# Causal attention: projections beside earlier attention, operands loaded per four batches, value products as four column tiles

## The chip, the cores and the metric

One core of one Trainium2 chip runs the whole program. The metric is device microseconds of one execution; the kernel before was run three times. Its profile is of one further execution, recorded by the hardware.

## The reference, cut to what matters

The program is one transformer block on x of 16 batches, 128 rows (tokens) and 256 columns. It does, in order: a masked attention over the 256 columns with 16 heads of 8 (`cond`), a causal attention over the 128 tokens with 16 query heads of 16 that share 4 key and value heads (`attn`), a residual addition, a small single-head masked attention (`cond2`), and a routed feed-forward layer with 64 experts. The change touches the causal attention and the end of the one ahead of it:

```python
q = einsum('bse,hed->bhsd', x, Wq) + bq        # 16 heads, d = 16
kg = einsum('bse,ged->bgsd', x, Wk) + bk       # 4 groups
vg = einsum('bse,ged->bgsd', x, Wv) + bv
k, v = repeat(kg, 4, axis=1), repeat(vg, 4, axis=1)
scores = einsum('bhqd,bhkd->bhqk', q, k) / sqrt(d)
scores = where(causal, -inf, scores)
out = einsum('bhqk,bhkd->bhqd', softmax(scores), v)
x = x + out
```

Here x is the output of the masked attention, in the program the tile `y_t`.

## The kernel before, in words

The program has one instruction stream for each engine, with semaphores between them, all written by hand; no planner orders anything. Every wait stands in its engine's queue, and what follows it in that queue waits too. SP issues most DMAs, POOL and ACT some.

*Masked attention* (PE lines 687 to 832) goes over batches b = -2 to 15 in eight units u each. While batch b's transposed scores are made (`keyed`), exponentiated (`weigh` on ACT) and multiplied by the values (`attend`, line 778, eight products per call, four column groups of 32 columns), the scores of a later batch are made (`score`, line 716) and their row maxima found on DVE (`largest`, line 1427). The maxima go, split in three bf16 parts, as extra rows into the operand, so that the second product already holds score minus maximum. While b is at most 10, `project_ahead` (line 690) projects a later pair of batches into PSUM bank 6, and ACT, DVE and POOL split the result into bf16 parts. SP clears the experts' rows and loads and stores operand pieces.

*Projection of the quads* (PE lines 838 to 855) comes when the last batch is normalised. For each of four quads (four batches), three fp32 projections m = 0, 1, 2 (two query halves; keys and values) go to banks 0 to 2; ACT copies each with its bias to `qa32` (lines 1260, 1263); DVE casts it to a bf16 first part (line 1479), POOL subtracts (line 1836), DVE casts the second part (line 1483), POOL subtracts the third (line 1840). SP stores the parts to DRAM (line 550), the values, turned by PE, likewise (line 552). The loop `rounds` runs this quad after quad.

*Causal attention* (PE lines 857 to 925) loads a batch's query, key and value operands from DRAM (`load_a`, lines 559 to 570: six DMAs with runs of 128 bf16 numbers, and one for the values), into a ring of four. In step b, PE makes the scores of batch b + 2 in four head groups (`score_a`, lines 862 and 864), DVE their maxima (line 1511), and PE the transposed scores of batch b with the maximum rows added (`keyed_a`, lines 883 and 884); ACT exponentiates (line 1281); PE multiplies each group by its values right after the next group's key product (`attend_a`, line 893, 32 columns of the array), ACT copies the result (line 1295), PE turns it back (`turn_y_a`, line 903), DVE divides, POOL adds x (line 1849), and SP stores `x1_d`. PE turns the maxima (`turn_max_a`, line 874), ACT, DVE and POOL split them into three parts, and ACT issues three DMAs that write them into the operand rows 96 to 98 (line 1288). Meanwhile SP loads one sixteenth of the first expert weights per step (line 538).

The later stages (from line 928) aren't changed.

## Time and profile before

| what | time |
|---|---|
| three runs | 984.12, 987.52, 988.0 us (median 987.52) |
| the profiled execution | 981.97 us, span 979.9 us |
| masked attention, to the first projection | to 287.66 us |
| projection of the quads, to the first causal score | 287.66 to 360.44 us |
| causal attention, to the end of its last value product | 360.44 to 504.99 us |
| later stages | to 979.9 us |

Times inside the profile count from the start of the span. An engine's busy time is the time in which at least one of its instructions ran; matmuls overlap, so PE can be busy without being at its peak. In the page as a whole PE is busy 753.5 us (77%), DVE 575.0 (59%), ACT 477.3 (49%), POOL 402.4 (41%). PEclk is the clock that TensorE was granted, as a share of its full 2.4 GHz; it is 1.0 or 0.5 at any moment. SPq rows are the times in which SP's queue issues a DMA.

### The profile page before, as it was taken

How to read it: one execution, taken by the hardware profiler on the slowest of the kernel's cores; microseconds unless marked ns; L12 is line 12 of the kernel's file. 1: busy time of each engine (PE TensorE's matmuls, PEld its weight loads, DVE VectorE, ACT ScalarE, POOL GpSimd, SP SyncE). 2: the span in 40 equal slices, each digit the busy share in tenths (PEclk: the TensorE clock that was granted, in tenths of full speed). 3: DMA queues.
4: the chain of work that ended last, by engine and by line, in shares of the span. 5: the costliest groups of instructions: out<-in, count | busy, mean ns of one | idle time of the engine just before them, and what ended most of it. 6: DMA issues, size and time to landing. Idle time of an engine off the chain costs nothing.

```text
span 979.9 us, 18793 instructions
## 1 busy us (share of the span) xinstructions
PE 753.5 (77%) x5241; PEld 461.1 (47%) x5255; DVE 575.0 (59%) x1571; ACT 477.3 (49%) x996; POOL 402.4 (41%) x475
## 2 busy tenths in 40 slices
PE   2888888888886228999968999996099999999500
PEld 0233333333342112333315777774088988889400
DVE  3787878888714433444422777877255655556276
ACT  2177777777761002444431344353067877777400
POOL 4443434333225410111110166667456777767500
PEclk8599999999998658999985899999589999999855
DMA  4565435443132254667542074564346766766597
GB/s 113 135 150 144 140 109 136 126 118 105 56 101 74 62 113 94 155 158 162 142 118 77 27 229 167 181 210 172 111 131 206 214 208 204 208 202 211 176 361 268
DMA packets 145448, 148.81 MB, mean 152 GB/s; under 512 B 60898, under 2 KB 130603, under 8 KB 144331
## 3 DMA queue, kind: packets, MB, share of 16 engines
q1 hardware_dynamic: 125850, 110.99, 41.6%
q0 software_dynamic: 15312, 34.24, 9.6%
q10 hardware_dynamic: 4192, 2.45, 0.8%
q8 instruction: 46, 0.75, 0.3%
q14 instruction: 48, 0.39, 0.1%
HBM read 96.12 MB, written 59.53 MB: 159 GB/s over the span
## 4 chain that ended last, share of the span: by engine, by line
PE 60%; DMA 12%; DVE 10%; issue 8%; POOL 5%; SPq 2%; ACT 2%; ACTq 0%; POOLq 0%; DVEq 0%
PE ps L778 7%; PE ps L893 6%; DVE weights_region L1427 6%; DMA step_region<-xs_d 5%; PE ps L1138 5%; PE ps L1120 5%; PE ps L716 4%; DMA step_region<-base_d 3%; PE ps L1027 3%; PE ps L1127 3%; PE ps L1055 2%; PE ps L794 2%; POOL xs_d L1868 2%; PE ps L968 2%; PE ps L987 2%
## 5 line engine op out<-in xcount | busy, mean ns | idle before, releaser
L1881 POOL DMA_INDIRECT y_tok<-step_region x159 | 153.3, 964 | 73.0 <-ACT step_region L1375 35.0
L1427 DVE TENSOR_REDUCE weights_region<-ps 128x2 f32<-128x512 f32 x256 | 163.8, 682 | 25.3 <-PE ps L716 24.8
L1207 ACT ACTIVATE weights_region<-ps 128x1024 f32<-128x1024 f32 x128 | 129.2, 1023 | 28.1 <-PE ps L760 27.5
L1868 POOL DMA_INDIRECT xs_d<-step_region x96 | 93.3, 971 | 98.0 <-DVE step_region L1630 70.9
L1731 DVE COPY step_region<-ps 128x256 f32<-128x256 f32 x159 | 67.4, 424 | 99.5 <-PE ps L1127 90.7
L716 PE MATMUL ps<-weights_region 51*128 51x256 bf16 x512 | 92.2, 287 | 35.9 <-DVE weights_region L1427 20.1
L1120 PEld LDWEIGHTS ps<-weights_region,step_region 128*128 128x128 f32 x636 | 94.2, 193 | 12.6 <-issue 3.0
L1120 PE MATMUL ps<-weights_region,step_region 128*128 x636 | 99.0, 279 | 0.3 <-DVE step_region L1731 0.3
L1138 PE MATMUL ps<-weights_region,step_region 128*128 x318 | 97.1, 388 | 0.3 <-ACT step_region L1370 0.3
L1375 ACT ACTIVATE step_region<-ps,step_region 128x256 f32<-128x256 f32 x159 | 75.3, 473 | 27.6 <-PE ps L1138 27.3
L760 PE MATMUL ps<-weights_region 54*128 54x256 bf16 x512 | 85.6, 275 | 0.2 <-ACT weights_region L1207 0.2
L1127 PE MATMUL ps<-id,step_region 128*128 128x128 f32 x318 | 62.8, 281 | 25.7 <-issue 18.4
L716 PEld LDWEIGHTS ps<-weights_region 51*128 51x128 bf16 x512 | 35.3, 96 | 94.3 <-DVE weights_region L1427 62.3
L1511 DVE TENSOR_REDUCE step_region<-ps 128x4 f32<-128x512 f32 x64 | 44.1, 689 | 55.0 <-PE ps L864 54.9
L778 PE MATMUL ps<-weights_region 128*32 128x256 f32 x1024 | 68.7, 385 | 3.4 <-issue 2.5
L1281 ACT ACTIVATE step_region<-ps 128x512 f32<-128x512 f32 x64 | 38.1, 597 | 62.0 <-PE ps L884 60.8
L893 PE MATMUL ps<-step_region 128*32 128x512 f32 x128 | 67.2, 612 | 0.5 <-ACT step_region L1281 0.5
L1794 POOL TENSOR_TENSOR weights_region<-weights_region 8x256 bf16<-8x256 f32 x32 | 20.0, 626 | 110.0 <-ACT weights_region L1191 109.7
L1365 ACT ACTIVATE step_region<-ps 128x128 f32<-128x128 f32 x159 | 44.1, 277 | 35.0 <-PE ps L1120 34.5
L1801 POOL DMA_DIRECT2D weights_region<-weights_region x96 | 50.1, 528 | 9.4 <-POOL weights_region L1794 9.4
L1370 ACT ACTIVATE step_region<-ps 128x128 f32<-128x128 f32 x159 | 44.0, 277 | 19.6 <-PE ps L1133 12.5
L1127 PEld LDWEIGHTS ps<-id,step_region 128*128 128x128 f32 x318 | 40.0, 144 | 28.8 <-issue 18.8
(225 smaller groups left out, 1404.5 us busy)
## 6 DMA issues: line engine op xcount, KB each, us to landing
step_region<-xs_d SPq DMA_DIRECT2D x159, 132.0 KB
step_region<-y_tok SPq DMA_DIRECT2D x16, 768.0 KB, 4.8
xs_d<-in_zeros SPq DMA_DIRECT2D x16, 528.0 KB, 4.0
weights_region<-in_w SPq DMA_DIRECT2D x16, 512.0 KB, 3.7
weights_region<-in_w SPq DMA_DIRECT2D x8, 1024.0 KB, 8.4
step_region<-x_d SPq DMA_DIRECT2D x16, 256.0 KB, 3.2
q_parts<-weights_region SPq DMA_DIRECT2D x24, 128.0 KB, 2.4
k_parts<-weights_region SPq DMA_DIRECT2D x24, 128.0 KB, 2.4
```

The costliest lines, as they stand in the source:

```text
L716: mm = pe.matmul(ps[:, SCORE + h % 2, c * T:(c + 1) * T], operand(q_op, b, h, ROW_MAX, c * 128, 128), operand(k_op, b, h, ROW_MAX, 0, T), ...
L760: mm = pe.matmul(ps[:, KEYED + 2 * (u % 2) + h % 2, c * T:(c + 1) * T], operand(k_op, b, h, ROWS, c * 128, 128), operand(q_op, b, h, ROWS, ...
L778: mm = pe.matmul(ps[32 * j:32 * j + 32, PV, 0:T], v_b[:, b % 2, c, 4 * g + j, :], probs[:, (2 * g + j // 2) % 4, j % 2, c, :], start=(c == ...
L893: pe.matmul(ps[32 * g:32 * g + 32, PV, :], v_a[:, r % RING_A, g, :], probs_a[:, g, :], start=True, stop=True).then_inc(a_pv, 1)
L1120: mm = pe.matmul(ps[:, HIDDEN + r % 2, 0:128], x_turned[:, r % 2, c, :], w1_all[:, bass.ds(known(r), 1), c * 128:(c + 1) * 128].rearrange( ...
L1127: mm = pe.transpose(ps[:, ROWS_T + r % 2, c * 128:(c + 1) * 128], x_rows[:, (r + 2) % AHEAD, c * 128:(c + 1) * 128], id32[:, :])
L1138: pe.matmul(ps[:, OUT + r % 2, 0:T], hidden_t[:, r % 2, :], w2_all[:, bass.ds(known(r - 2), 1), :].rearrange("p e t -> p (e t)"), start=Tr ...
L1207: act.activation(probs[:, u % 4, :, :, :].rearrange("p h c t -> p h (c t)"), ps[:, 2 + 2 * (u % 2):4 + 2 * (u % 2), :], ACT.Exp).then_inc( ...
L1375: act.activation(y_sb[:, (r - 2) % AHEAD, :], ps[:, 4 + r % 2, 0:T], ACT.Copy, scale=x_rows[:, (r - 2) % AHEAD, T + 1:T + 2]).then_inc(d_y ...
L1427: dve.tensor_reduce(neg_max[:, b % 2, :, h], ps[:, h % 2, :].rearrange("p (c t) -> p c t", c=KC), AX.X, ALU.max, negate=True).then_inc(max ...
L1868: pool.indirect_dma_start(xs_d, bass.IndirectOffsetOnAxis(ap=send_to[:, k, b, j:j + 1], axis=0), x6[:, k, b, j, :], None).then_inc(c_sent[ ...
L1881: pool.indirect_dma_start(y_tok, bass.IndirectOffsetOnAxis(ap=store_to[:, k:k + 1], axis=0), y_sb[:, k, :], None).then_inc(d_out[k], 16)
```

## The change

1. The stage of the quads' projections goes. A unit (n, m), one projection of quad n with its copy, casts, subtractions and stores, is done at a place of its own: five in batches 11 to 15 of the masked attention (bank 6), seven in steps -3 to 5 of the causal attention (bank 4). Each wait counts units now (`3 * n + m + 1`). The projection's weights are loaded in batch 4, POOL's memsets are done in batch 3.
2. Operands are loaded for a quad at a time, by head group: 24 DMAs with runs of 512 numbers, into two slots. Quad 0 is loaded in batch 14; quads 1 to 3 in steps 4n - 5 and 4n - 4. `q_a` lies in the region of the weights now.
3. The values don't go through DRAM: PE turns them into bank 5 and DVE copies them to `v_a`, which holds all 16 batches.
4. The four value products of a batch stand together in the next step, behind one wait for its last exponential; `probs_a` is doubled.
5. Scores run three steps ahead instead of two; the maxima are turned two steps ahead, and POOL issues the three maximum rows instead of ACT.
6. SP's expert-weight load waits for the first exponential of its step. The causal steps are unrolled (they were a loop of four).

```diff
+COND_UNITS = {11: (0, 0), 12: (0, 1), 13: (0, 2), 14: (1, 0), 15: (1, 1)}
+CAUSAL_UNITS = {-3: (1, 2), -1: (2, 0), 0: (2, 1), 1: (2, 2), 3: (3, 0), 4: (3, 1), 5: (3, 2)}
+VALUE_TURNS = {-3: 0, -2: 1, 2: 2, 6: 3}
...
+        q_a = [q_a0, weights_region.carve([128, H, QUAD * S], BF16)]
+        k_a = step_region.carve([128, 2, G, QUAD * S], BF16)
+        v_a = step_region.carve([S, B, G, 32])
...  SP
+            def store_a(n, m):
+                sp.wait_ge(a_third, 3 * n + m + 1)
+                for p in range(PARTS):
...
+                    sp.dma_start(dst.rearrange("a h d t -> (a h) d t"), src).then_inc(a_parts_out, 16)
+            def load_a(n, g):
+                if n == 0 and g == 0:
+                    sp.wait_ge(a_set, 3)
+                if g == 0:
+                    sp.wait_ge(a_parts_out, 16 * 3 * PARTS * (n + 1))
+                row = 0
+                for size in RUNS:
+                    sp.dma_start(q_a[n % 2][row:row + size * DA, HG * g:HG * (g + 1), :],
...
+                    sp.dma_start(k_a[row:row + size * DA, n % 2, g:g + 1, :],
...
+                if b == 14:
+                    for g in range(G):
+                        load_a(0, g)
...
+                if b in COND_UNITS:
+                    store_a(*COND_UNITS[b])
...  SP, causal step
+                if there(b):
+                    sp.wait_ge(a_exp, G * b + 1)
+                    load_weights(w1_all, w1, b * (E // B), E // B)
+                for n in range(1, B // QUAD):
+                    for j in range(G):
+                        if b == QUAD * n - 5 + j // 2:
...
+                            load_a(n, j)
+                if b - 1 in CAUSAL_UNITS:
+                    store_a(*CAUSAL_UNITS[b - 1])
+                if there(b - 1):
+                    store_x1(b - 1)
...  PE, masked attention
+            def project_a(n, m, bank):
...
+                for c in range(KC):
+                    w = wqa[:, c, m * 128:(m + 1) * 128] if m < 2 else wkva[:, c, :]
+                    mm = pe.matmul(ps[:, bank, :], w, y_t[:, c, n * QUAD:(n + 1) * QUAD, :].rearrange("p b s -> p (b s)"),
...
+                if g == 0 and b in COND_UNITS:
+                    n, m = COND_UNITS[b]
+                    pe.wait_ge(qa32_done, 3 * n + m + 1)
...
+                    if u == 1 and b in COND_UNITS:
+                        pe.wait_ge(pv_copied, 4 * b)
+                        project_a(*COND_UNITS[b], PV)
...  PE, causal step
-            def attend_a(b, r, g):
-                pe.wait_ge(a_exp, G * b + g + 1)
-                if g == 0 and there(b - 1):
+            def attend_a(b):
+                pe.wait_ge(a_exp, G * b + G)
+                if b % QUAD == 0:
+                    pe.wait_ge(va_copied, b // QUAD + 1)
+                if there(b - 1):
                     pe.wait_ge(a_copied, b)
-                pe.matmul(ps[32 * g:32 * g + 32, PV, :], v_a[:, r % RING_A, g, :], probs_a[:, g, :],
-                          start=True, stop=True).then_inc(a_pv, 1)
+                for g in range(G):
+                    mm = pe.matmul(ps[32 * g:32 * g + 32, PV, :], v_a[:, b, g, :], probs_a[:, b % 2, g, :],
+                                   start=True, stop=True)
+                mm.then_inc(a_pv, 1)
...
+            def step(b):
                 for g in range(G):
+                    if there(b + 3):
+                        score_a(b + 3, g)
                     if there(b):
+                        keyed_a(b, g)
+                    if there(b - 1) and g == 0:
+                        attend_a(b - 1)
+                    if there(b + 2) and g == 0:
+                        turn_max_a(b + 2)
+                    if b in CAUSAL_UNITS and g == 1:
+                        n, m = CAUSAL_UNITS[b]
+                        pe.wait_ge(qa32_done, 3 * n + m)
+                        project_a(n, m, PROJECT)
                     if there(b - 1) and g == 2:
                         turn_y_a(b - 1)
+                    if b in VALUE_TURNS and g == 3:
+                        turn_v(VALUE_TURNS[b])
...  ACT: masked attention, then causal step
+                    if b in COND_UNITS and u == 2:
+                        copy_a(*COND_UNITS[b], 6)
...
+                    if there(b - 1) and g == 1:
+                        copy_pv(b - 1)
+                    if b in CAUSAL_UNITS and g == 2:
+                        copy_a(*CAUSAL_UNITS[b], 4)
...
-                        for p in range(PARTS):
-                            act.dma_start(q_a[ROW_MAX_A + p:ROW_MAX_A + p + 1, (r + 1) % RING_A, :, :],
-                                          max_split_a[:, k, p, :]).then_inc(a_max_in[k], 16)
...  DVE: masked attention, then causal step
+                    if b in COND_UNITS and u == 4:
+                        first_a(*COND_UNITS[b])
+                    if b in COND_UNITS and u == 7:
+                        second_a(*COND_UNITS[b])
...
+                    if b - 1 in CAUSAL_UNITS and g == 1:
+                        second_a(*CAUSAL_UNITS[b - 1])
+                    if there(b - 1) and g == 3:
+                        normalise_a(b - 1)
+                    if b in CAUSAL_UNITS and g == 3:
+                        first_a(*CAUSAL_UNITS[b])
+                    if b in VALUE_TURNS and g == 3:
+                        copy_v(VALUE_TURNS[b])
...  POOL, causal step (in masked attention: rest_a ahead of the second half's maxima, third_a at the batch's end)
+                if there(b + 2):
+                    pool.wait_ge(a_max_second, b + 3)
...
+                    for p in range(PARTS):
+                        pool.dma_start(q_a[(b + 2) // QUAD % 2][ROW_MAX_A + p:ROW_MAX_A + p + 1, :, at:at + S],
+                                       max_split_a[:, k, p, :]).then_inc(a_max_in[k], 16)
+                if b - 1 in CAUSAL_UNITS:
+                    third_a(*CAUSAL_UNITS[b - 1])
                 if there(b - 1):
+                    add_input(b - 1)
+                if b in CAUSAL_UNITS:
+                    rest_a(*CAUSAL_UNITS[b])
```

## Rows read from the trace of the kernel before

**Rows 1.** Stage windows: us; busy us of PE, PEld, DVE, ACT, POOL; PEclk; DMA share; GB/s

```profile
45.70:287.60 241.90, 201.06 (x2270) 91.29 (x2270) 185.95 (x402) 182.41 (x291) 88.86 (x141) 0.99 0.44 121
287.60:360.40 72.80, 27.58 (x64) 12.33 (x66) 24.26 (x28) 7.59 (x12) 29.86 (x24) 0.70 0.26 71
376.00:492.00 116.00, 115.07 (x545) 39.98 (x556) 48.97 (x94) 46.26 (x95) 14.84 (x26) 0.99 0.62 140
```

**Rows 2.** Instruction groups by form, 287.6 to 360.4 us: busy us, mean ns | idle before

```profile
L1483 DVE CAST weights_region<-weights_region 128x512 bf16<-128x512 f32 x8 | 8.3, 1046 | 3.1 <-POOL weights_region L1836 3.1
...
L1479 DVE CAST weights_region<-weights_region 64x512 bf16<-64x512 f32 x4 | 4.5, 1134 | 1.3 <-ACT weights_region L1263 1.3
L1479 DVE CAST weights_region<-weights_region 128x512 bf16<-128x512 f32 x8 | 3.1, 424 | 29.8 <-DMA va_d<-weights_region 25.7 <-ACT weights_region L1260 4.1
...
L1836 POOL TENSOR_TENSOR weights_region<-weights_region 128x512 f32<-128x512 f32 x8 | 11.0, 1386 | 38.2 <-DVE weights_region L1479 38.2
```

**Rows 3.** Waits, 287.6 to 360.4 us: total us, times, longest us

```profile
ACT weights_region L1260 <- POOL weights_region L1840: 33.5, 3, 14.4
...
DVE weights_region L1479 <- DMA va_d<-weights_region: 25.7, 3, 8.7
```

**Rows 4.** PE's timeline, first projection and first causal score: start us, length us

```profile
287.66 3.67 PE L844 MATMUL ps<-step_region,wqa 128*128 128x512 f32 x8 [0.65 <-DVE step_region L1445]
...
360.44 0.63 PE L864 MATMUL ps<-step_region 96*128 96x128 bf16 x4 [26.51 <-DMA step_region<-va_d]
```

**Rows 5.** PE's timeline, parts of causal steps

```profile
381.11 0.28 PE L874 MATMUL ps<-id,step_region 128*16 128x128 f32 x1
381.31 1.04 PE L893 MATMUL ps<-step_region 128*32 128x512 f32 x2
382.29 0.39 PE L862 MATMUL ps<-causal_q,id 128*128 128x512 bf16 x1
...
383.18 0.38 PE L862 MATMUL ps<-causal_q,id 128*128 128x512 bf16 x1
...
387.09 0.66 PE L903 MATMUL ps<-id,step_region 128*128 128x128 f32 x4
...
389.53 0.28 PE L874 MATMUL ps<-id,step_region 128*16 128x128 f32 x1
```

**Rows 6.** Windows of ACT's L1207, one batch's eight: batches 10 and 11

```profile
201.72:217.38 15.66, 8.08 (x8) 1.00 0.48 127
217.38:231.92 14.54, 8.08 (x8) 1.00 0.35 97
```

**Rows 7.** Timeline of SP's DMA issues

```profile
199.27 1.28 SPq L459 DMA_DIRECT2D weights_region<-q_parts  x3
...
296.72 4.08 SPq L550 DMA_DIRECT2D qa_parts<-weights_region  x6
```

**Rows 8.** PE's timeline, one call of the masked attention's value products

```profile
252.63 1.07 PE L778 MATMUL ps<-weights_region 128*32 128x256 f32 x16
```

**Rows 9.** Maximum rows from POOL: timeline, and DMA issues (KB, us to landing)

```profile
251.55 1.56 POOL L1801 DMA_DIRECT2D weights_region<-weights_region  x3 [0.29 <-POOL weights_region L1794]
...
weights_region<-weights_region POOLq DMA_DIRECT2D x96, 4.0 KB, 2.6
```

**Rows 10.** Instruction groups, 376 to 492 us

```profile
L1511 DVE TENSOR_REDUCE step_region<-ps 128x4 f32<-128x512 f32 x54 | 37.2, 689 | 35.3 <-PE ps L864 35.3
L1281 ACT ACTIVATE step_region<-ps 128x512 f32<-128x512 f32 x54 | 32.2, 597 | 52.8 <-PE ps L884 51.6
```

**Rows 11.** Chain of waits, last value products of the causal attention

```profile
503.24 1.75 PE ps L893 x4
```

**Rows 12.** PE's timeline before the first key products, and the window after

```profile
371.83 0.61 PE L883 MATMUL ps<-causal_k,id 128*128 128x512 bf16 x1 [2.09 <-DMA step_region<-step_region]
...
371.30:378.10 6.80, 6.05 (x17) 1.90 (x18) 1.37 (x2) 1.38 (x3) 0.42 (x1) 0.50 0.41 104
```

More of the change, by code:

```diff
@@ L330, in program @@
         block = ctx.enter_context(nc.Block())
-        def rounds(engine, n, body):
-            body(0)
-            with engine.Fori(1, n) as i:
-                body(i)
-        def is_first(i):
-            return isinstance(i, int) and i == 0
         def attention_steps(step):
@@ L349, in scored, with causal_steps @@
             return (b + 1, u + 4) if u < 4 else (b + 2, u - 4)
-        def causal_steps(engine, step):
-            for b in range(-2, FIRST_STEP):
-                step(b, b)
-            laps = (B - 3 - FIRST_STEP) // RING_A
-            with engine.Fori(0, laps) as i:
-                for k in range(FIRST_STEP, FIRST_STEP + RING_A):
-                    step(i * RING_A + k, k)
-            for b in range(FIRST_STEP + laps * RING_A, B):
-                step(b, b)
+        def causal_steps(step):
+            for b in range(-3, B + 1):
+                step(b)
         def pair_steps(step):
@@ L1265, in _, with step @@
-            rounds(act, B // QUAD, copy_a)
-            def step(b, r):
-                for g in range(G):
-                    k = (r + 1) % 2
-                    if there(b + 1) and g == 0:
-                        act.wait_ge(a_turned, b + 2)
-                        if there(b - 1):
-                            act.wait_ge(a_max_in[k], 48 * lap_of(b + 1, r + 1, 2))
-                        act.activation(max_split_a[:, k, 0, :], ps[0:H, 7, 0:S], ACT.Copy).then_inc(a_max_first, 1)
-                    if there(b - 1) and g == 0:
+            def step(b):
+                k = b % 2
+                for g in range(G):
+                    if there(b - 1) and g == 1:
@@ L1285, in step @@
-                    if there(b + 1) and g == 2:
-                        act.wait_ge(a_max_third, b + 2)
-                        for p in range(PARTS):
-                            act.dma_start(q_a[ROW_MAX_A + p:ROW_MAX_A + p + 1, (r + 1) % RING_A, :, :],
-                                          max_split_a[:, k, p, :]).then_inc(a_max_in[k], 16)
+                        if g == 0 and there(b - 2):
+                            act.wait_ge(a_pv, b - 1)
+                        act.activation(probs_a[:, b % 2, g, :], ps[:, 2 + g % 2, :], ACT.Exp).then_inc(a_exp, 1)
@@ new lines, in step @@
+                    if there(b + 2) and g == 0:
+                        act.wait_ge(a_turned, b + 3)
+                        if there(b):
+                            act.wait_ge(a_max_in[k], 48 * (b // 2 + 1))
+                        act.activation(max_split_a[:, k, 0, :], ps[0:H, 7, 0:S], ACT.Copy).then_inc(a_max_first, 1)
+                    if there(b + 2) and g == 2:
+                        act.wait_ge(a_max_rest, b + 3)
+                        act.activation(max_split_a[:, k, 1, :], max_rest_a[:, k, :], ACT.Copy).then_inc(a_max_second, 1)
```

330 lines of the change are left out of this document (143 added, 187 removed).

## The prediction

> **What bounds the kernel now.** I read the stage windows first [rows 1]. Three stretches concern this change. From 45.7 to 287.6 us (masked attention of 16 batches) PE is busy 201 of 242 us. From 287.6 to 360.4 us (quads projected, split, stored, loaded again) no engine is busy more than 30 of 72.8 us and DMA moves in 0.26 of its time: this stretch is latency. From 376 to 492 us (causal attention) PE is busy 115.07 of 116 us, DVE 48.97, ACT 46.26, POOL 14.84.
>
> Then the groups and the waits of the middle stretch. DVE's cast of a 128x512 operand takes 424 ns alone, but 1134 ns (the 64-row form) and 1046 ns (the second part) where POOL's subtractions of 1386 ns run beside it [rows 2]. ACT's copy of the next quad waits 33.5 us for POOL's last part of the quad before, DVE 25.7 us for the store of the values [rows 3]: quads follow one another and don't overlap. The first projection stands at 287.66, the first causal score at 360.44 [rows 4].
>
> Then one causal step on PE [rows 5]. From one row-maximum turn (L874) to the next it is 389.53 - 381.11 = 8.42 us. A head group's score and key products take 383.18 - 382.29 = 0.89; one value product 382.29 - 381.31 = 0.98; the row-maximum turn 381.31 - 381.11 = 0.20; the four output turns at most 0.66. So 4 x 0.89 + 4 x 0.98 + 0.20 + 0.6 = 8.28, and 0.14 is left for waits: PE sets the step, and its four value products are 3.92 us of it, each on 32 of the array's columns.
>
> **The change, part by part** (times of the profiled execution: 981.97 us, around a span of 979.9).
>
> *Removed stretch.* Nothing from 287.66 to 360.44 stays as a stage of its own: **-72.8 us**. The wait for the last normalised batch stands before 287.66 and stays.
>
> *Five units inside masked attention (b = 11 to 15).* A batch that projects ahead (one fp32 matmul of 512 columns in two records, with its casts) takes 15.66 us, one that doesn't 14.54 [rows 6]: 1.12 for one. A unit has two: between 2 x 0.98 = 1.96 (the value product's row, also two records of 512 columns) and 2.24; I take 2.0, as ACT's copy, DVE's two casts and POOL's two subtractions come once per unit, in the places where earlier batches split an operand pair. PE's first value product of the batch now waits for ACT's copy, one unit of eight after the projection: covered by two rounds of scores. 5 x 2.0 = **+10 us**; ends +3 (hidden in the waits of late batches, which have fewer scores) and +25 (5 each, if casts stretch as in rows 2 and the copy comes late). On SP, the seven weight loads of b = 4 stand ahead of operand loads due over a batch later; quad 0's 24 loads in b = 14, at 0.43 us [rows 7] some 10 us, have that batch and the next as cover. The memsets in b = 3 fall on POOL, which is busy 89 of 242 us. Nothing for these; without cover the loads would cost up to 10.
>
> *Value products.* Four, back to back, to four column groups. Masked attention has that form: 16 records of 256 columns, as many columns as four value products, in 1.07 us [rows 8]. So 3.92 becomes 1.07, **-2.85 per step**; bounds 0.98 (one product) and 3.92 (no overlap). The Trainium skill (TensorE: Matmul & The Clock Gate, Part 3: Packing small matmuls) has four row tiles at 3.07 times and three column tiles at 2.38 times. By its 3.07 the products would take an estimated 1.28 and 16 steps 3.4 us more than I count; the row here shows 3.92/1.07 = 3.7.
>
> *What is late next.* PE's step becomes 8.28 - 2.85 = 5.43, say 5.45. DVE works 48.97/13.8 = 3.6 per step (116/8.42 = 13.8 steps), ACT 3.4: both fit. The value products of batch b-1 now wait for its fourth exponential, while PE does a score and a key product, 0.89; the exponential takes 0.60 [rows 10], with handover 0.7: no stall. All of PE's step is queued behind that wait, so an exponential late by x costs x. POOL issues the maximum rows, 1.56 us for three [rows 9], ahead of the unit's third part and the x addition; they land after 2.6 [rows 9] and are due two steps on, by my sum 1 to 2 us before PE asks: nothing, and x per step if late by x. ACT loses these issues.
>
> *Units beside causal attention.* Seven: two in the ramp, five in steps 0, 1, 3, 4 and 5, at 1.8 on PE, **+9.0**; value turns in steps 2 and 6, as the output turns, 0.65 each, **+1.3**. POOL in a unit step: 14.84/13.8 = 1.1 + 1.56 + 2 x 1.3 = 5.3 of 7.2; DVE 3.6 + 2 casts (0.42 to 1.1 each) = 4.4 to 5.8 of 7.2. Both hidden.
>
> *Ramp.* Three steps of scores alone, paced by DVE's reduce of 0.69 [rows 10] and the unit. From the first score: a unit after the second score to 2.7; reduces 3 and 4 end at 4.5; a cast (its copy waits for the value turn) and the value copy end at 5.8; four reduces with maximum and cast end at 9.4, a value copy at 9.8; the third step's unit ends at 11.9 and its scores at **12.8**. Bounds 10 (PE and DVE perfectly overlapped) and 18 (at half clock).
>
> *Operand loads.* Runs are 1024 bytes instead of 256. Quad 1, from the first score: last cast 7.9, POOL's third part behind maximum rows 11.3, three stores of 0.68 [rows 7] to 13.2, landed near 15.5; the four groups of six loads issued by 17.8, 20.1, (expert weights) 23.3, 25.6, each landing 2.6 later. PE asks at 20.1, 22, 26 and 27.5: 2 us late in all. Quad 3: its unit in step 5; third part 7.3 us into step 6, stores landed 5.5 into step 7, last group landed some 13 into step 8, asked for at 8 to 9: 5 us late. Quad 2 has steps with units ahead and is in time. **+7**; ends 0 and +15 (each quad 5).
>
> *Causal stage summed.* Ramp 12.8; 13 full steps x 5.45 = 70.9; 3 last steps without scores x 3.9 = 11.7; units 9.0; turns 1.3; loads 7; last exponential and value products 1.7: 114.4. Before, from 360.44 to the end of the last value products (503.24 + 1.75 = 504.99 [rows 11]), 144.5: **-30 us**. What follows 504.99 stays.
>
> Sum: -72.8 + 10 - 30 = -92.8, so 889 for a profiled execution. The three timed runs have a median of 987.52, 5.5 above the profiled one: 894.5. The load stalls are the softest term and rest on one long chain, so I shade by 2.5: **892 us**.
>
> **Rivals.**
> 1. *The step doesn't get shorter*: loads or POOL's row stores set 8.42 again, units inside it: 13 x 8.42 + 12.8 + 11.7 + 1.7 = 135.7, -8.8 instead of -30: 894.5 + 21 = 916. For: DMA moves in 0.62 of 116 us already [rows 1]. Against: four times longer runs, and POOL idle for 101 of 116.
> 2. *Column tiles don't overlap*: 16 x 2.85 = 46, less 7 of stalls then hidden: 892 + 39 = 931. Against: rows 8.
> 3. *Units dear in masked attention*: +25 instead of +10: 907. For: casts of 1.0 to 1.1 us beside POOL [rows 2]; against: there three units are in work at once, here one. The Trainium skill (GPSIMD Engine Reference, 1. Specifications) says that POOL shares its SBUF interfaces with DVE, with contention for DVE in a two-port mode or with two SBUF inputs; rows 2 agree.
> 4. *No load stalls, units half hidden*: 892 - 7 - 5 = 880.
> 5. *Slower than before: PE at 1.2 GHz through the causal stage.* PE sat idle 2.09 us before 371.83, and from 371.3 to 378.1 the granted clock was 0.50, the lower of its two levels [rows 12]. If each step had such a gap ahead of its first key product (POOL's row stores late by two steps' slack and 2 us), PE's 5.43 would double: steps of 12.9, 13 of them 168; last three 29; ramp 26; units and turns 21; end 3: 247 against 144.5. So 987.5 - 72.8 + 10 + 102 = 1027. It decides from gaps of about 2 us in each step. Against: the 1 to 2 us of slack.
>
> **How the numbers follow.** Chances: forecast 0.68, rival 1 0.07, rival 2 0.03, rival 3 0.08, rival 4 0.11, rival 5 0.03. The forecast's own terms (loads 0 to 15, units 3 to 25, ramp 10 to 18), not all at an end together, give 880 to 908; the range 876 to 911 takes rivals 3 and 4 in and leaves out 1, 2, 5 and some of the tails. A measurement here tells about 0.5%, 5 us, from no change. Slower by more: rival 5, 0.03. Within: 0.01, nothing lies there but a mixture of 2 and 5. Faster: 0.96.
>
> **What would show it.** In the changed profile the first causal score follows the last masked normalisation within 1 us, near 297; eight value records take 1.0 to 1.1 us; steps without units last 5.3 to 5.6, with units about 7.2; batches 11 to 13 last 16 to 17; PE waits for operand loads only near steps 1 and 9; the granted clock stays 1.0 from masked attention on. Wrong if steps stay above 7 with PE waiting for POOL or DMA, if batches 11 to 15 grow by over 4 us each, or if what follows the causal stage moves by over 5 us.

## The result and the profile after

The changed kernel takes 907.89 us (median of four runs, 901.0 to 913.62), the kernel before 987.76 beside it: a ratio of 0.920, with a 95% interval of 0.913 to 0.927. The profiled execution took 906.59 us around a span of 904.8. The forecast was 892, the range 876 to 911: the time lies in the range, 16 us above the forecast. One step of the sum missed by more than that, and others took part of it back.

Stage windows of the changed kernel, which answer to [rows 1] (columns as there): masked attention up to the first causal score, and the causal attention.

```profile
46.70:304.10 257.40, 211.34 (x2290) 95.81 (x2289) 189.65 (x412) 186.15 (x296) 101.02 (x151) 0.98 0.45 122
304.10:435.90 131.80, 107.11 (x700) 53.08 (x700) 63.05 (x128) 57.57 (x119) 56.67 (x93) 0.92 0.63 170
```

The stage of 72.8 us without a busy engine is gone. But in the causal stage PE is busy 107 of 132 us at a mean granted clock of 0.92. Before, it was busy 139 of 145 us at 0.95 over the whole stage (360.4 to 505.0 us), and 115 of 116 at 0.99 in the full steps of [rows 1]. PE no longer sets this stage alone.

PE's timeline: the first causal score, then the marks of a step without a unit and of one with a unit. These answer to [rows 4] and [rows 5].

```profile
304.14 0.38 PE L843 MATMUL ps<-causal_q,id 128*128 128x512 bf16 x1 [0.76 <-DVE step_region L1450]
...
344.94 1.07 PE L877 MATMUL ps<-step_region 128*32 128x512 f32 x8
...
346.93 1.88 PE L700 MATMUL ps<-step_region,wqa 128*128 128x512 f32 x4
...
351.82 0.64 PE L877 MATMUL ps<-step_region 128*32 128x512 f32 x4
...
410.51 1.06 PE L877 MATMUL ps<-step_region 128*32 128x512 f32 x8
411.51 0.28 PE L855 MATMUL ps<-id,step_region 128*16 128x128 f32 x1
411.62 0.38 PE L843 MATMUL ps<-causal_q,id 128*128 128x512 bf16 x1
...
413.39 0.60 PE L888 MATMUL ps<-id,step_region 128*128 128x128 f32 x4
413.82 0.38 PE L843 MATMUL ps<-causal_q,id 128*128 128x512 bf16 x1
...
415.68 0.64 PE L877 MATMUL ps<-step_region 128*32 128x512 f32 x4
```

The first score comes at 304.14, not near 297. The eight value records take 1.06 to 1.07 us, where four products were 3.92 apart: the column tiles run together, as in [rows 8]. A step without a unit takes 415.68 - 410.51 = 5.17 us, one with a unit 351.82 - 344.94 = 6.88. Both are below the forecast.

So the steps are short, and still the stage is long. PE's waits in the causal stage name the reason (total us, times, longest us); the second group, from PE's timeline, shows the last wait for quad 1 and the last for quad 3 (idle time before, in brackets); the third, from the chain of waits, shows the landings that ended the long waits of quads 1, 2 and 3 (start us, us).

```profile
PE ps L843 <- DMA step_region<-ka_parts: 19.4, 6, 5.6
```

```profile
333.30 0.61 PE L843 MATMUL ps<-causal_q,id 128*128 128x512 bf16 x1 [3.13 <-DMA step_region<-ka_parts]
...
400.39 0.61 PE L843 MATMUL ps<-causal_q,id 128*128 128x512 bf16 x1 [5.56 <-DMA step_region<-ka_parts]
400.79 0.63 PE L845 MATMUL ps<-step_region,weights_region 96*128 96x128 bf16 x4
```

```profile
328.42 4.82 DMA step_region<-ka_parts
...
362.38 5.17 DMA step_region<-ka_parts
...
394.38 5.96 DMA step_region<-ka_parts
```

A load was to land 2.6 us after its issue; the ones that matter took 4.8 to 6.0. PE's six waits are 5.8 us in all for quad 1, 5.0 for quad 2 and 8.6 for quad 3. After the last wait of each quad PE's products are slow for a while: 0.63 us where 0.38 is usual. The clock was granted at 0.50 for 6.8 us from 332.4, from 366.5 and from 397.3. The windows of stretches in which loads are under way show the traffic around them (last columns: clock, DMA share, GB/s; the share adds up the times of packets that overlap, so it can pass 1).

```profile
360.00:365.00 5.00, 2.57 (x11) 1.08 (x9) 1.30 (x3) 2.03 (x4) 2.62 (x3) 1.00 1.05 237
...
390.00:395.00 5.00, 3.14 (x23) 1.12 (x23) 1.27 (x2) 1.48 (x4) 1.23 (x2) 1.00 1.05 257
395.00:400.00 5.00, 0.00 (x0) 0.00 (x0) 0.30 (x2) 0.46 (x1) 0.00 (x0) 0.73 1.16 213
```

By the share the DMA engines are busy all the time there, and from 395 to 400 PE does nothing at all. That is the first candidate for the late landings. SP's queue is the second candidate. It issues a quad's loads one by one, here the first two and the last of quad 2:

```profile
352.08 0.33 SPq L482 DMA_DIRECT2D weights_region<-qa_parts  x1
352.45 0.44 SPq L485 DMA_DIRECT2D step_region<-ka_parts  x1
...
365.20 0.42 SPq L485 DMA_DIRECT2D step_region<-ka_parts  x1
```

With 0.47 us from one issue to the next, 24 take 11.3 us, and here they took 13.5, with the weights, an x and an x1 between them.

### The profile page after: what moved, and what is told of

It reads as the page before. It is cut to its first block, busy times and chain, and to the rows that moved or that the text cites. A ratio compares the mean times of both kernels' runs of the same rounds, so it can differ in the third digit from the quotient of the medians.

```text
span 904.8 us, 18292 instructions
## 1 busy us (share of the span) xinstructions
PE 702.5 (78%) x5255; PEld 455.8 (50%) x5255; DVE 559.8 (62%) x1571; ACT 476.5 (53%) x996; POOL 424.1 (47%) x523
## 4 chain that ended last, share of the span: by engine, by line
PE 57%; DMA 16%; DVE 11%; issue 6%; SPq 3%; POOL 3%; ACT 3%; ACTq 0%; POOLq 0%; DVEq 0%
DMA step_region<-xs_d 7%; PE ps L772 7%; DVE weights_region L1432 6%; PE ps L1136 5%; PE ps L1118 5%; PE ps L707 4%; DMA step_region<-base_d 3%; PE ps L1025 3%; PE ps L1125 3%; PE ps L1053 3%; PE ps L788 3%; POOL xs_d L1888 2%; DMA step_region<-ka_parts 2%; PE ps L966 2%; PE ps L672 2%
## 5 line engine op out<-in xcount | busy, mean ns | idle before, releaser
L1118 PEld LDWEIGHTS ps<-weights_region,step_region 128*128 128x128 f32 x636 | 94.3, 193 | 12.5 <-issue 3.2
L1363 ACT ACTIVATE step_region<-ps 128x128 f32<-128x128 f32 x159 | 44.1, 278 | 20.2 <-PE ps L1131 13.4
L1136 PEld LDWEIGHTS ps<-weights_region,step_region 128*128 128x128 f32 x318 | 48.1, 191 | 1.8 <-issue 0.5
```

Of the source, the lines that this page charges most:

```text
L1118: mm = pe.matmul(ps[:, HIDDEN + r % 2, 0:128], x_turned[:, r % 2, c, :], w1_all[:, bass.ds(known(r), 1), c * 128:(c + 1) * 128].rearrange( ...
L1136: pe.matmul(ps[:, OUT + r % 2, 0:T], hidden_t[:, r % 2, :], w2_all[:, bass.ds(known(r - 2), 1), :].rearrange("p e t -> p (e t)"), start=Tr ...
```

## Experiments

Each set of runs was timed beside the kernel before, which took 982.9 to 987.8 us from set to set. So ratios are compared, and a time that was expected is turned into a ratio with the time of the kernel before in the set that it was worked out from. "Stage" is the time from the first causal score to the end of the last value product, "load waits" is what PE waits for operand loads in it, both from the one profile of each kernel.

| kernel | ratio (interval) | first score | stage | load waits, times |
|---|---|---|---|---|
| before | 1 | 360.4 | 144.5 | |
| changed | 0.920 (0.913 to 0.927) | 304.1 | 130.4 | 19.4, 6 |
| e1 twelve loads | 0.922 (0.919 to 0.926) | 302.3 | 130.7 | 18.2, 6 |
| e2 weights later | 0.912 (0.907 to 0.917) | 302.2 | 122.8 | 11.5, 7 |
| e3 tiles apart | 0.951 (0.947 to 0.954) | 303.0 | 152.9 | 3.0, 3 |
| e4 copy first | 0.915 (0.909 to 0.922) | 296.8 | 127.5 | 14.7, 8 |
| e5 = e1 + e2 + e4 | 0.914 (0.910 to 0.917) | 296.8 | 123.5 | 12.0, 4 |
| e6 before, tiles alone | 1.014 (1.005 to 1.023) | 361.8 | 161.9 | |
| e8 e6, operands early | 0.989 (0.984 to 0.994) | 361.8 | 133.8 | |
| e9 = e2 + e4 | 0.911 (0.906 to 0.915) | 296.2 | 120.1 | 10.7, 7 |
| e10 no operand loads | 0.900 (0.896 to 0.905) | 303.4 | 103.2 | 0 |
| e11 e9, 18 loads at once | 0.905 (0.902 to 0.909) | 296.6 | 112.9 | 4.5, 3 |
| e12 e9, 24 loads at once | 0.905 (0.899 to 0.912) | 297.0 | 117.5 | 11.2, 9 |
| e13 e5, 12 loads at once | 0.915 (0.908 to 0.923) | 297.3 | 123.6 | 12.4, 3 |

The intervals of e1, e2 and e4 overlap that of the changed kernel, so what these edits gain is read from the profiles. Such a reading has a spread of its own: e4 leaves the code of the causal stage as it is, and its load waits are 14.7 us where the changed kernel's are 19.4.

**How much the loads cost (e10).** The loads of quads 1 to 3 are left out and every batch uses quad 0's operands.

```diff
-                            load_a(n, j)
+                            if j == 0:
+                                sp.wait_ge(a_parts_out, 16 * 3 * PARTS * (n + 1))
...
-                n, slot, at = G * b + g, b // QUAD % 2, b % QUAD * S
+                n, slot, at = G * b + g, 0, b % QUAD * S
-                    pe.wait_ge(a_op_in[g], 16 * 2 * PARTS * (b // QUAD + 1))
+                    pe.wait_ge(a_op_in[g], 16 * 2 * PARTS)
```

> The changed kernel with the 72 operand loads of quads 1 to 3 left out: all sixteen batches are scored with the operands of quad 0, so those batches attend with the wrong operands; units, stores, copies and the expert weights' chunks stay. Theory M (the load term of the causal stage is what TensorE waits plus the slow clock after each wait: 19.4 us of waits and some 7 to 8 us in three stretches of 6.8 us at half clock): no wait on operands, no low clock in the causal stage, steps of 5.2 and 6.9 us throughout, and 878 to 884 us. Rival N (without the loads other waits take their place, as the units' copies or the max rows, or the stage after takes the gain back): 890 us or more. The prediction on record had 7 us for the loads, which would give 901.

884.88 us. The window of its whole causal stage:

```profile
303.30:407.90 104.60, 99.05 (x700) 49.57 (x700) 60.36 (x128) 57.52 (x119) 57.09 (x93) 1.00 0.52 158
```

PE is busy 99 of 104.6 us at full clock, with the same 700 matmuls. The stage is 130.4 - 103.2 = 27.2 us shorter: 19.4 us of waits and 7.8 of slow clock, the size that theory M gave. The second part fits the rows: in the three stretches at half clock PE was busy 15.3 us, and half of that is 7.7. The ratio of 0.900 lies between M's band (878 to 884 of 987.8 is 0.889 to 0.895) and N's (from 0.901 on): in this profile the later stages took 5.7 us longer than in the changed kernel's (475.9 against 470.2). That is the taking back that N named, in small; nothing else took the place of the load waits.

**What makes the loads late: issues or bytes (e1, e2).** e1 issues two head groups in one DMA, twelve per quad. e2 moves the expert weights' sixteenths out of the steps with loads.

```diff
# e1
-            def load_a(n, g):
+            def load_a(n, h):
+                heads, groups = slice(2 * HG * h, 2 * HG * (h + 1)), slice(2 * h, 2 * h + 2)
# e2
+W1_AT = {1: (0,), 2: (1,), 5: (2,), 6: (3,), 9: (4, 5), 10: (6, 7), 11: (8, 9), 12: (10, 11), 13: (12, 13), 14: (14,), 15: (15,)}
...
-                    load_weights(w1_all, w1, b * (E // B), E // B)
+                    for k in W1_AT.get(b, ()):
+                        load_weights(w1_all, w1, k * (E // B), E // B)
```

> The changed kernel with a quad's operands loaded in 12 DMAs instead of 24 (two head groups each), the same bytes. In the changed kernel PE waits 19.4 us in six places for these loads, and after each quad's wait the granted clock is 0.5 for 6.8 us. Theory A (SP's issuing, 0.47 us per DMA, 24 in a row, makes the loads late): 5.6 us less per quad, the waits shrink to 2 to 6 us in all, at least two of the three low-clock windows go, and the kernel is 15 to 24 us faster than the changed one (near 888). Theory B (the bytes on the DMA engines, or the landing, make them late): the waits stay within 3 us of 19.4 and the time within 5 us.

> The changed kernel with the expert weights' 16 chunks loaded in causal steps 1, 2, 5, 6 and 9 to 15 only, never in a step that loads operands (512 KB less in each such step). Theory A (SP's issuing): one issue of 0.47 us less per load step, so the waits of 19.4 us shrink by 1 us per quad, 2 to 5 us in all with the clock. Theory B (bytes): a third of the bytes of those steps go, some 1.8 us of all engines' time per step, and the waits shrink by 3 us per quad or more, 9 to 15 us in all.

e1: 909.53 us, the same as the changed kernel. Its loads, by kind (KB each, median us to landing), and a window while they run:

```profile
weights_region<-qa_parts SPq DMA_DIRECT2D x8, 384.0 KB, 6.4
...
step_region<-ka_parts SPq DMA_DIRECT2D x8, 96.0 KB, 6.9
```

```profile
355.00:360.00 5.00, 2.28 (x15) 1.08 (x13) 1.84 (x5) 1.09 (x3) 3.98 (x7) 0.81 1.11 258
```

In the changed kernel the same rows read 192 KB and 3.6 us, 48 KB and 3.9. With half the issues the loads land nearly twice as late, and the waits stay. SP's issuing alone (theory A) falls. But it isn't the expert weights beside them that make the large loads late. e13 and e12 (below) both have these weights elsewhere, e13 with twelve loads per quad and e12 with 24. Their windows while quad 1's loads run, in that order:

```profile
315.00:320.00 5.00, 0.54 (x4) 0.04 (x1) 1.32 (x3) 1.07 (x3) 4.00 (x6) 0.90 1.15 174
...
315.00:320.00 5.00, 2.49 (x18) 0.68 (x16) 1.71 (x3) 2.11 (x5) 4.09 (x6) 1.00 0.65 170
```

The bytes per time are about the same (174 and 170 GB/s), the share is 1.15 in e13 and 0.65 in e12, and the loads land after 6.1 to 7.7 us in e13 and 2.4 to 3.0 in e12. So a share above 1 doesn't say by itself that bytes are the limit. Why the large loads keep the engines busy for longer isn't shown.

e2: 902.4 us, and the load waits fall from 19.4 to 11.5, by 7.9, which lies between A's 2 to 5 and B's 9 to 15. From e4 to e9, by the same edit, they fall from 14.7 to 10.7.

```profile
355.00:360.00 5.00, 3.60 (x21) 1.83 (x19) 1.83 (x4) 1.98 (x5) 2.48 (x3) 1.00 0.64 160
```

With the weights elsewhere the DMA share is 0.64 there, and loads still come late: the weights' traffic was one limit, not the only one.

**The rest of the load waits (e5, e9, e11, e12, e13).** e9 joins e2 and e4 (below), e5 adds e1's twelve loads. e12 and e13 are e9 and e5 with all loads of a quad issued in one step, each as soon as the place in the operand is free. e11 does that too, with the keys of two head groups in one load: 18 per quad.

```diff
# e11, the issue of one quad
+                for g in range(G):
+                    if n > 1:
+                        sp.wait_ge(a_exp, G * b + g + 1)
+                    if g % 2:
+                        load_k(n, g // 2)
+                    load_q(n, g)
```

> The changed kernel with three edits together: twelve loads of two head groups each in place of 24 per quad, the expert weights' chunks moved out of the steps in which operands are loaded, and ScalarE's copy of a unit ahead of the value copy and exponential in batches 11 to 15. Theory I (bytes on the DMA engines and SP's issuing are two limits, one behind the other, and with both eased little is left): TensorE's waits for operand loads in the causal stage 3 to 6 us against 19.4 in the changed kernel, 18.2 with fewer issues alone and 11.5 with fewer bytes alone; with the 5.9 us of the copy's order 884 to 892 us. Rival J (what is left after the bytes is the way from the projection's store through DRAM to the load, which both edits leave): waits near 11 us, and 894 to 899 us.

> The changed kernel with two edits: the expert weights' chunks moved out of the steps in which operands are loaded (alone 902.4 us, waits for loads 11.5 us) and ScalarE's copy of a unit ahead of the value copy and exponential in batches 11 to 15 (alone 903.7 us, first score 5.9 us earlier). If the two gains add: 896 to 899 us, 24 issues per quad and waits of about 11 us as before the second edit. If the stage after takes back what it is given (the clock's low stretches there move by as much): 901 to 904 us.

> The kernel with the expert weights moved and the copy first (892.3 us, waits on loads 10.7 us) with 18 loads per quad instead of 24: the key operands of two head groups in one load, the query operands as before, and each load issued as soon as the exponentials that used its place are done, all in one step. The same bytes. Theory O (at this load of the DMA engines SP's 0.47 us for each issue sets the landing of the last group): a quad's issuing falls by 2.8 us, the waits from 10.7 to 3 to 6 us, and 885 to 889 us. Rival P (the DMA engines, which run at 0.6 to 0.8 there, take the same bytes no faster, as with twelve loads per quad, 897 us): waits of 10 us or more and 891 to 897 us.

> The kernel with the expert weights moved and the copy first (892.3 us against 982.9 before, waits on loads 10.7 us) with the 24 loads of a quad issued in one step, each group as soon as the exponentials that used its place are done, in place of two steps. The kernel with 18 loads had both fewer issues and this early start (waits 4.5 us, ratio 0.905). Theory Q (what mattered there was the start: the second half of the loads stood a step later behind SP's other issues): waits 4 to 7 us and a ratio of 0.903 to 0.907. Theory R (the number of issues mattered): waits stay at 9 to 11 us, ratio 0.909 to 0.912.

> The kernel with all three edits (twelve loads per quad, 897.5 us against 982.9 before, waits on loads 12.0 us) with the twelve loads issued in one step in place of two. If the start sets the waits (Q): 3 to 6 us of waits, ratio 0.902 to 0.907. If large loads land late because the DMA engines are full (landing 6.4 to 7.9 us for twelve loads, against 2.5 to 3.1 for 24), the first groups still come late: waits 8 us or more, ratio 0.909 to 0.914.

e5 took 897.47 us (0.914) with 12.0 us of waits: nearer J than I (by ratio above J's too, as 894 to 899 of 987.1 is 0.906 to 0.911). But J's reason, the way through DRAM, can't be what is left: e11 keeps that way and waits 4.5 us. e9 has a ratio of 0.911, at the end of its first band (896 to 899 of 987.1 is 0.908 to 0.911), and its interval reaches into the second (from 0.913): that the gains of e2 and e4 add fits, but isn't shown. e11's waits fell as theory O had it; its ratio of 0.905 is just above O's band (885 to 889 of 982.9 is 0.900 to 0.904). e12 is split: PE waits as long as in e9, as R had it, but in nine short waits, the longest 1.9 us, and no part of the stage ran at low clock. Its time doesn't tell Q from R, as its interval holds both. e13's waits stay, against Q. Waits of e9, e11, e12 and e13, in that order:

```profile
PE ps L845 <- DMA step_region<-ka_parts: 10.7, 7, 2.7
```

```profile
PE ps L851 <- DMA step_region<-ka_parts: 4.5, 3, 2.1
```

```profile
PE ps L843 <- DMA step_region<-ka_parts: 11.2, 9, 1.9
```

```profile
PE ps L844 <- DMA step_region<-ka_parts: 12.4, 3, 5.5
```

From e12 to e11 the keys are joined and the order within a quad changes (the first group's queries ahead of all keys). The waits go from 11.2 to 4.5, the stage from 117.5 to 112.9, but the time doesn't show it: the ratio is 0.905 for both. Joining the queries as well (e13, landing 6.1 to 7.7 us) makes the first group late by 5.5 and the stage 123.6: PE needs the first quarter long before the last. The Trainium skill (DMA: Bandwidth & Descriptors, Rules for kernel authors) advises to coalesce many small transfers into one large one, and says that below 64 KB one pays mostly overhead. These runs fit the mark, but don't show it: the waits fell where key loads of 16 to 48 KB were joined, in which the changed order has a part that wasn't separated, and not where query loads of 64 to 192 KB were joined too.

**The units in masked attention (e4).** Batches, by the windows of ACT's exponentials (batches 10 and 11 of the changed kernel, as in [rows 6]):

```profile
204.05:219.71 15.66, 8.09 (x8) 1.00 0.47 124
219.71:237.10 17.39, 8.21 (x8) 1.00 0.31 80
```

A unit costs 17.39 - 14.54 = 2.85 us, not 2.0. ACT's and PE's timelines in batch 11:

```profile
226.71 0.42 ACT L1197 ACTIVATE weights_region<-ps 128x256 f32<-128x256 f32 x1 [2.93 <-PE ps L735]
227.00 1.01 ACT L1205 ACTIVATE weights_region<-ps 128x1024 f32<-128x1024 f32 x1
227.90 0.69 ACT L1215 ACTIVATE weights_region<-ps,bqa_scaled 128x512 f32<-128x512 f32 x1
```

```profile
223.60 1.88 PE L700 MATMUL ps<-step_region,wqa 128*128 128x512 f32 x4
...
228.69 1.07 PE L772 MATMUL ps<-weights_region 128*32 128x256 f32 x16 [1.11 <-ACT weights_region L1205]
```

PE has the projection ready at 225.4. ACT idles, then copies the values, exponentiates, and only then copies the unit (227.90 to 228.59); PE's value products, which need its bank, start at 228.69 after 1.11 us of idling. The row blames an exponential, but that one had ended at 228.0: a wait for several things is put down to one of them. e4 moves the copy ahead.

```diff
                 for u in range(8):
+                    if b in COND_UNITS and u == 2:
+                        copy_a(*COND_UNITS[b], 6)
                     if ahead and u == 2:
                         copy_values(b + 1)
```

> The changed kernel with ACT's copy of a unit, in batches 11 to 15, ahead of that round's value copy and exponential instead of behind them. In the changed kernel these batches grew by 2.83 us each: 1.8 us in which PE streams the unit, and about 1.0 in which PE's first value product waits for an exponential that stands behind ACT's copy. Theory C (the order on ACT costs the second part): the batches grow by 1.8 to 2.0 only, 4 to 5 us less in all. Rival D (the growth is PE's streaming and the bank alone): within 1 us of the changed kernel in these batches.

903.67 us. The batch falls to 16.20, and the copy now stands where ACT was idle:

```profile
219.40:235.60 16.20, 8.12 (x9) 1.00 0.32 88
```

```profile
224.21 0.69 ACT L1215 ACTIVATE weights_region<-ps,bqa_scaled 128x512 f32<-128x512 f32 x1 [1.75 <-PE ps L700]
```

So 1.19 of the 2.85 us was the order on ACT, as theory C had it, and 1.66 is left, a little less than C's 1.8 to 2.0; PE's projection streams for about that long (223.60 to 225.4).

**What the column tiles are worth (e3, e6, e8).** e3 keeps all of the change but puts score and key products between the four value products.

```diff
+                    if there(b - 1) and g in (1, 2):
+                        attend_a(b - 1, 2 * g - 1)
                     if there(b):
                         keyed_a(b, g)
-                    if there(b - 1) and g == 0:
-                        attend_a(b - 1)
+                    if there(b - 1) and g in (0, 1):
+                        attend_a(b - 1, 2 * g)
```

> The changed kernel with its four value products no longer back to back: score and key matmuls of the same step stand between them, so that no two column tiles are on TensorE together. Loads, units and copies are untouched. Theory G (the overlap of the column tiles is what shortens the step): the value records go back from 1.07 us for the four together to about 3.9 us, a step without a unit from 5.17 to about 8.0, with a unit from 6.88 to about 9.7; part of it falls into the 19 us for which TensorE waits for operand loads now, which shrink to 5 or less; 11 steps at +2.8 less 15 us of waits is about +20, to +40 if the waits stay: 925 to 945 us. Rival H (the step is set by ScalarE, VectorE or the loads, and the shorter value products only made room): at most +8 us, 908 to 916.

932.89 us: theory G. Its step without a unit is 8.75 us, its load waits 3.0 us, its clock never falls in the stage. PE's timeline, the value products of one step:

```profile
412.33 1.04 PE L876 MATMUL ps<-step_region 128*32 128x512 f32 x2
...
413.42 0.38 PE L843 MATMUL ps<-causal_q,id 128*128 128x512 bf16 x1
413.63 0.39 PE L845 MATMUL ps<-step_region,weights_region 96*128 96x128 bf16 x4
413.95 1.04 PE L876 MATMUL ps<-step_region 128*32 128x512 f32 x2
...
415.47 1.05 PE L876 MATMUL ps<-step_region 128*32 128x512 f32 x2
```

The overlap saves 8.75 - 5.17 = 3.58 us per step, more than the 2.85 that the products alone would give. From the score's second part to the value product behind it are 0.32 us, where bf16 products follow each other after 0.22, and a step has four such places instead of one: 0.3 us. The output turn starts 0.3 us later behind its key product. The last 0.1 is open. Yet the stage is only 152.9 - 130.4 = 22.5 us longer, where 13 full steps lose 46.5: about half of that was, in the changed kernel, waiting for loads and slow clock.

e6 does the same thing to the kernel before: its four value products together, nothing else. e8 is e6 with the query and key operands issued when the exponentials of the batch before are done, not its copy; the values still wait for that copy.

```diff
# e6, against the kernel before
+            def attend_a(b, r):
+                pe.wait_ge(a_exp, G * b + G)
...
+                for g in range(G):
+                    mm = pe.matmul(ps[32 * g:32 * g + 32, PV, :], v_a[:, r % RING_A, g, :], probs_a[:, r % 2, g, :],
# e8, against e6
-                        sp.wait_ge(a_copied, b)
+                        sp.wait_ge(a_exp, G * b)
```

> The kernel before with one part of the change alone: the four value products back to back in the next step, into four column groups, probabilities doubled; quads projected and operands loaded as before. Theory E (PE sets the step): the causal step goes from 8.42 to 5.5 to 5.9 us, the causal stage from 144.5 to 102 to 110, the kernel to 945 to 952. Rival F (the seven loads per batch with runs of 256 bytes, 0.62 of the DMA engines' time before, set the step once PE needs less): steps of 6.5 us or more, with PE or SP waiting for loads, the kernel at 960 or above.

> The kernel before with the four value products as column tiles back to back (as in the run of the tiles alone, 1003 us, step about 10.2), but the score and key operands of batch b+3 are issued as soon as the exponentials of batch b-1 are done, where the tiles-alone kernel waited for the copy of its value products; the value operand still waits for that copy. Theory K (a ring from the copy over SP's issues, the landing, the score and the exponential back to the copy sets the step): with value products and copy, about 1.7 us, and their handovers out of the ring the step falls by 1.7 to 2.5 us to about 8 us, the clock's dips go, and the time is 955 to 975 us. Rival L (seven issues and the landing alone take the step, wherever they begin): the step stays at 9.8 or above and the time within 8 us of 1003.

e6 is slower than the kernel before, by a ratio of 1.014 (1.005 to 1.023), though each value product is as fast as in the changed kernel. Its step is about 10.2 us. SP's issues and PE's timeline show a ring:

```profile
393.48 1.44 SPq L567 DMA_DIRECT2D step_region<-qa_parts  x3
394.96 1.41 SPq L567 DMA_DIRECT2D step_region<-ka_parts  x3
396.41 0.68 SPq L570 DMA_DIRECT2D step_region<-va_d  x1
...
402.38 1.86 SPq L567 DMA_DIRECT2D step_region<-qa_parts  x3
```

```profile
399.15 0.39 PE L863 MATMUL ps<-causal_q,id 128*128 128x512 bf16 x1 [1.19 <-DMA step_region<-va_d]
...
400.32 1.06 PE L895 MATMUL ps<-weights_region,step_region 128*32 128x512 f32 x8
...
408.65 0.60 PE L863 MATMUL ps<-causal_q,id 128*128 128x512 bf16 x1 [3.02 <-DMA step_region<-va_d]
```

The place of a batch's operands comes free when its value products are copied; SP then issues seven loads, they land, PE scores and multiplies, ACT copies, and so on. Value products a step later make the ring longer, and beside ten of these waits the granted clock is 0.5 for 3.4 us. Rival F's size came about, but its reason (bytes) did not: the DMA share from 376 to 492 us is 0.55, where [rows 1] has 0.62. e8, with the ring shorter, took 971.45 us; its steps last 6.5 to 9.1 us, 7.7 in the mean. The step is theory K's; the ratio of 0.989 (0.984 to 0.994) is just above its band (0.967 to 0.988), and the stretches at half clock go from twelve to five, not away.

## Why the prediction came out as it did

The sum of the prediction against the two profiles, in us:

| term | predicted | measured | from |
|---|---|---|---|
| removed stretch | -72.8 | -72.8 | |
| start of masked attention | 0 | +2.3 | batch 11 begins at 219.71, before at 217.38 [rows 6] |
| five units | +10 | +14.1 | batch periods, last batch to first score |
| causal stage without load waits | 107.4 - 144.5 | 103.2 - 144.5 | e10 |
| operand loads | +7 | +27.2 | e10 |
| later stages | 0 | -4.7 | 470.2, before 474.9 |
| profiled execution | 889.2 | 906.6 | |

- *Removed stretch*: right. Nothing of the old stage is left, and the first score follows the last normalisation by 0.76 us.
- *Five units*: the term was mis-sized, 2.83 us each instead of 2.0. The failing sentence is "covered by two rounds of scores": ACT's copy wasn't covered, because it stood behind an exponential on ACT. e4 shows 1.19 us of it. Rival 3's reason, casts stretched by POOL as in [rows 2], didn't come about: none of the ten casts of batches 11 to 15 ran beside a POOL operation, and they take 408 to 420 ns. Casts in the causal steps that began beside one did take longer: 1.59 us at 338.16 and 372.46, 0.54 at 322.75.

```profile
L1420 DVE CAST weights_region<-weights_region 128x512 bf16<-128x512 f32 x4 | 1.7, 418 | 0.0
```

- *Value products and step*: right in mechanism, 1.06 where 1.07 was taken from [rows 8]. By the Trainium skill's factor of 3.07 for four row tiles (TensorE: Matmul & The Clock Gate, Part 3: Packing small matmuls) the estimate was 1.28; the trace has 3.92/1.06 = 3.7. The step came out 0.28 below the 5.45, because the turns cost 0.11 and 0.43 instead of 0.20 and 0.6. Rivals 1 and 2 fall; e3 shows what rival 2 would have been: 932.89, forecast 931. That these two agree is luck: the rival stood 39 us above the forecast of 892, e3 stands 25 above the changed kernel's time (31 by the ratios).
- *Operand loads*: the term that failed, 27.2 instead of 7, beyond the end of +15 that the prediction gave it. PE waited 5.8 us for quad 1 instead of 2, 5.0 for quad 2 instead of 0, 8.6 for quad 3 instead of 5, and 7.8 came through the clock, which the sum had at nothing. The chain up to quad 1's landed stores was right (15.3 us after the first score, 15.5 forecast); what follows was not. Three inputs were wrong. The landing of 2.6 us is that of POOL's rows of 4 KB [rows 9]; the kernel before had query loads of the same sizes as here, and the largest landed after 3.9 (KB each, median us to landing):

```profile
step_region<-qa_parts SPq DMA_DIRECT2D x16, 192.0 KB, 3.9
```

  "Quad 2 has steps with units ahead and is in time" is wrong: PE waited 5.02 us for it. And the expert weights were counted as an issue on SP, not as bytes; with them moved away the stage is 7.6 us shorter (e2). The prediction named the DMA share of 0.62 for rival 1, and didn't carry it on: 0.62 of 144.5 us are 90 us of busy engines, in a stage of 114.4 that is 0.78 in the mean, and more where loads stand together (measured 0.64 over the stage, and 1.05 to 1.16 in the windows above).
- *Clock*: "stays 1.0" is wrong. Rival 5's half clock came about three times, not in every step, and behind operand loads, not POOL's row stores. It is the 7.8 us above, and was not in the sum for the load waits, though [rows 12] had shown 2.09 us of idling beside a low clock.
- *Start and later stages*: +2.3 and -4.7. What the change put into batches 3 and 4 cost nothing, as forecast: both take 15.67 us, as before. The +2.3 is there by batch 1, where the clock was low for 41.0 us, before for 34.1; e1 and e9, with 34.1, reach batch 11 within 0.5 us of the kernel before. After the causal stage, where no code changed, the clock was low for 120.5 us, before for 133.1. In the profiles of all kernels here the later stages took 470 to 480 us. So both belong to this execution rather than to the change; that the clock's low stretches cause them was not tried. The correction of +5.5 from the profiled execution to the median came out as +1.3.

That the time lies in the range is in part luck. Loads, units and start came out 20.2, 4.1 and 2.3 us above the sum, and 2.5 had been shaded off. The causal stage without load waits (4.2), the later stages (4.7) and the correction (4.2) took 13.1 us back, and the last two follow from no step of the prediction.

Of the kernels with all their loads e11 has the lowest median, 890.6 us, with a ratio to the kernel before of 0.905 (0.902 to 0.909) against 0.920 (0.913 to 0.927) for the changed kernel: it beats both. From e12 (0.905) and e9 (0.911) its time can't be told. Whether the fewer issues or the order within a quad (queries of the first group ahead of all keys) makes its waits short was not separated.

## What to carry to other kernels

When a change shortens a stage that also carries bulk transfers, divide the bytes by the new time and look where the loads bunch: they can become the next limit, and a wait can cost again through the clock (here 19.4 us of waits and 7.8 of slow clock). Price a load by rows of the same size under the same traffic, and count the issues of one queue in series. The same edit made the causal stage 17.4 us longer in the kernel before (e6) and makes it 22.5 us shorter in the changed one (e3): ask which ring passes through the place that it moves.

## What the runs showed of the hardware

- Four fp32 column tiles of 32 columns and 512 moving columns run at 3.7 times the speed of one after another (1.06 us for eight records). Apart, among bf16 products, each costs about 0.1 us more than its own 0.98, and the step grew by 3.58 instead of 2.85 (e3).
- Half as many DMAs of twice the size landed nearly twice as late (3.6 against 6.4 us, e1, with a share of 1.11 at 258 GB/s). They did so with less traffic around them as well (6.1 us, share 1.15 at 174 GB/s, e13).
- Waits of 1.9 us and less, nine of them, left the clock at full speed for the whole stage (e12). In the changed kernel it fell to half for 6.8 us during the waits of 3.1, 5.0 and 5.6 us, and not at the one of 3.0. But the length of a wait alone doesn't tell: in e2 it fell for 6.8 us at 361.0, beside waits of 1.4 and 1.5 us.
- DVE's casts of 512 columns took 0.41 to 0.43 us where no POOL operation on tensors ran as they began, and 1.59 us where they began beside a subtraction of 1.1 us (changed kernel, 338.16 and 372.46).
